# A four-layer fused image kernel: constants generated on the chip, regrouped bilinear sums, and key spreads and zone casts at other places

## The diff under test

Constants: the identity is made by GpSimd (a memset and an `affine_select`), the head, query, quarter and channel masks by VectorE from it and by memsets, instead of two DMA loads (`consts`, `ident`). The value masks' zeroing moves from GpSimd to VectorE.

Attention: the lower spreads of row 0's second half of keys move ahead of the first block on VectorE; the two spreads of row 1 that VectorE did between blocks go to GpSimd, as do the two casts of the zone masks, ahead of the blocks. GpSimd copies the identity for both rows at the start.

Convolution layer: GpSimd's weight preparation waits until the staged copies are done.

Deformable layer: the corner products are added to the column product before one multiplication by `cols`, which replaces the multiplication of `down` and `up` by `cols` on GpSimd; the second half's y offsets and the sigmoid mask are spread by DMA instead of TensorE; the halo above is written by ScalarE; the third chunk is copied out by ScalarE alone; VectorE makes all difference images ahead of all sums; the last product is `row` instead of `above`; nine warming matmuls instead of 14; the group statistics use fewer small operations.

```diff
-            sp.dma_start(keep["consts"][:, :], d["consts"]).then_inc(s["consts_loaded"], 16)
-            sp.dma_start(ident[:, :], d["ident"]).then_inc(s["id_loaded"], 16)
+            for r in range(NROW):
+                sp.dma_start(xw[:, r, :], d["xw"][:, r, :]).then_inc(xw_part[r], 16)
             sp.dma_start(wqk[:, :], d["wqk"]).then_inc(s["w_loaded"], 16)
+            sp.dma_start(zones_in[:, :], d["zones"]).then_inc(s["zones_loaded"], 16)
+            sp.dma_start(zone_keys_in[:, :, :], d["zone_keys"]).then_inc(s["zones_loaded"], 16)
...
-        SPREAD_AT = {3: 0, 5: 1}
-        VECTOR_SPREAD_AT = {4: 2, 5: 3}
+        SPREAD_AT = {3: 0, 4: 1, 5: 2, 6: 3}
-        POOL_HEADS = ((2, 3), range(NH))
+        POOL_HEADS = ((1, 2, 3), range(NH))
...
# GpSimd, start
+            nc.gpsimd.memset(ones[:, :], 1.0).then_inc(s["ones_set"], 1)
+            nc.gpsimd.affine_select(ident[:, :], ones[:, :], [[-1, P]], ALU.is_equal, 0.0, base=0, channel_multiplier=1)\
+                .then_inc(s["id_ready"], 1)
...
+            for r in range(NROW):
+                for p in range(2):
+                    set_identity(nc.gpsimd.tensor_copy, r, p, s["eye_pool"])
+            pool.wait_ge(s["zones_loaded"], 32)
+            nc.gpsimd.tensor_copy(zones[0:NZONE, :], zones_in[:, :]).then_inc(s["zones_ready"], 1)
+            nc.gpsimd.tensor_copy(zone_keys[0:NZONE, :, :], zone_keys_in[:, :, :]).then_inc(s["zones_ready"], 1)
...
# VectorE, start
+            for b in range(NQ):
+                nc.vector.memset(qmask[C * b:C * b + C, b % 2:b % 2 + 1], SCALE).then_inc(s["masks_set"], 1)
+            for r in range(NROW):
+                nc.vector.memset(Vm[r][:, :, :], 0.0).then_inc(s["v_zero"], 1)
+            dve.wait_ge(s["id_ready"], 1)
+            nc.vector.tensor_reduce(keep["quarter"][:, :], ident..., AX_X, ALU.add).then_inc(s["masks_set"], 1)
+            nc.vector.tensor_reduce(keep["per_channel"][:, :], ident..., AX_X, ALU.add).then_inc(s["channel_sums"], 1)
+            nc.vector.tensor_copy(keep["channel"]..., keep["per_channel"]....broadcast_to([P, NQ, C])).then_inc(s["channel_ready"], 1)
+            nc.vector.tensor_reduce(head_mask[:, :], keep["per_channel"]..., AX_X, ALU.add).then_inc(s["masks_set"], 1)
...
             spread_part(0, 0, range(NH))
             spread_part(0, 1, [h for h in range(NH) if h not in POOL_HEADS[0]])
+            spread_part(1, 0, range(NH))
...
-                    if n == 1:
-                        spread_part(1, 0, range(NH))
-                        dve.wait_ge(s["zones_zero"], 2)
-                        dve.wait_ge(s["zones_loaded"], 32)
-                        nc.vector.tensor_copy(zones[0:NZONE, :], zones_in[:, :]).then_inc(s["zones_ready"], 1)
-                        nc.vector.tensor_copy(zone_keys[0:NZONE, :, :], zone_keys_in[:, :, :]).then_inc(s["zones_ready"], 1)
-                    if r == 0 and w in VECTOR_SPREAD_AT:
-                        dve.wait_ge(s["k_copied"], 3)
-                        spread(1, KEY_BANKS[2], slice(0, TOK), PARTS[1][0], VECTOR_SPREAD_AT[w])
...
# convolution layer, GpSimd
-            pool.wait_ge(s["fv_ready"], len(FIELDS))
+            copied(pool, len(CHUNKS))
             prepare_late(nc, pool, keep)
...
# deformable layer, GpSimd
-            corners(0)
-            ...
+            TT(sums[0][:, :], sums[0][:, :], lifted[0][:, :], ALU.add).then_inc(s["corners_joined"], 1)
+            TT(sums[0][:, :], sums[0][:, :], cols[0][:, :], ALU.mult).then_inc(s["cols_applied"], 1)
+            TT(fields[:, :], base[0][:, :], ridge[0][:, :], ALU.add).then_inc(s["fields_ready"], 1)
# SyncE
+            line = tanh[1][OWN + HEAD_Y:C * (NQ - 1) + OWN + HEAD_Y + 1:C, :].rearrange("q (o n) -> q o n", o=1)
+            sp.dma_start(spread_y[:, :], line.broadcast_to([NQ, C, CH])).then_inc(s["ty_moved"], 16)
+            for u in range(NCH):
+                sp.wait_ge(s["head_ready"], 2 + 2 * u)
+                for b in range(NQ):
+                    row = C * b + OWN + HEAD_MASK
+                    line = sig[u][row:row + 1, :].rearrange("q (o n) -> q o n", o=1)
+                    sp.dma_start(own_mask[C * b + OWN * u:C * b + OWN * (u + 1), :], line.broadcast_to([1, OWN, CH])).then_inc(s["mask_moved"], 16)
# VectorE
             column_steps(0)
             row_steps(0)
             corner_steps(0)
+            column_steps(1)
+            corner_steps(1)
+            row_steps(1)
+            cross(0)            # crossed = below * down
+            add_column(0)       # sums = column + crossed
+            lift(0)             # lifted = above * up
+            TT(ridge[0][:, :], bank("row", 0), rows_[0][:, :], ALU.mult).then_inc(s["row_used"], 1)
+            cross(1)
+            add_column(1)
+            add_pixel(0)        # base = pixel * vecs + sums
+            lift(1)
+            TT(sums[1][:, :], sums[1][:, :], lifted[1][:, :], ALU.add).then_inc(s["joined_here"], 1)
+            TT(sums[1][:, :], sums[1][:, :], cols[1][:, :], ALU.mult).then_inc(s["applied_here"], 1)
+            add_pixel(1)
+            for i, part in enumerate(HALVES):
+                dve.wait_ge(s["last_done"], i + 1)
+                TT(ridge[1][:, part], banks[LAST[i]][:, part], rows_[1][:, part], ALU.mult).then_inc(s["row_used"], 1)
# TensorE
-            keep_warm(nc, banks[5], ident[:, :], 14)
+            keep_warm(nc, banks[5], ident[:, :], 9)
...
-            spread(DY, tanh[1], banks[TY][:, :]).then_inc(s["ty_done"], 1)
-            pe.wait_ge(s["parts_ready"], 3)
-            spread(DX, tanh[1], banks[TX][:, :]).then_inc(s["tx_done"], 1)
+            spread(DX, tanh[1], banks[TX[1]][:, :]).then_inc(s["tx_done"], 1)
             products("below", 0); products("above", 0); products("column", 1)   # shortened, with their waits
-            mask: two spreads of sig; row 1; below 1; above 1 in two halves
+            below 1; above 1 (waits below_used 1); row 1 in two halves (waits column_used 1, row_used 1)
             for i in range(len(HALVES)):
-                sum_fields(0, i)                 # fields of u = 0
+                sum_fields(1, base[1], i, first=True)
+            for i in range(len(HALVES)):
+                sum_fields(0, fields, i)
             for i in range(len(HALVES)):
-                sum_fields(1, i)
+                pe.wait_ge(s["row_used"], 2 + i)
+                sum_fields(1, ridge[1], i, last=True).then_inc(s["summed"], 1)
```

More of the change, by code:

```diff
@@ L1160, in deform_layer @@
         sums = [mem.sb(f"sums{u}", [P, CH]) for u in range(NCH)]
-        terms = [mem.sb(f"term{i}", [P, CH]) for i in range(5)]
-        V = [mem.sb(f"fields{u}", [P, CH]) for u in range(NCH)]
+        spread_y = mem.sb("spread_y", [P, CH])
+        crossed, lifted, ridge, base = ([mem.sb(f"{n}{u}", [P, CH]) for u in range(NCH)] for n in ("crossed", "lifted", "ridge", "base"))
+        fields = mem.sb("fields", [P, CH])
         y, relu = mem.sb("y3", [P, CH]), mem.sb("relu3", [P, CH])
         ystats = mem.sb("ystats", [P, NCH, 6])
-        gv, gw = mem.sb("gv", [P, 4]), mem.sb("gw", [P, 5])
+        gv, gw = mem.sb("gv", [P, 2]), mem.sb("gw", [P, 5])
         groot, primed = mem.sb("groot", [P, 1]), mem.sb("primed", [P, 1])
         banks = [mem.bank(f"b3{i}", [P, CH]) for i in range(8)]
-        group_sums = banks[0][:, 0:4]
+        group_sums = banks[5][:, 0:2]
         names = ("halo_above halo_below xn_ready staged copied_act copied_dve xd_ready yd_ready xyd_ready pixel_done column_done row_done below_done above_done "
-                 "head_ready ty_done tx_done mask_done cols_ready parts_ready mask_ready corner_parts first_terms joined first_summed second_terms "
-                 "last_done folded summed masked y_stats group group_mm group_a biased relu res out").split()
+                 "head_ready ty_done tx_done ty_moved mask_moved cols_ready parts_ready below_used column_used above_used row_used pixel_used "
+                 "corners_joined cols_applied joined_here applied_here fields_ready last_done summed masked y_stats group group_mm group_a biased relu res out").split()
         s = {n: mem.sem("l3_" + n) for n in names}
@@ L1188, in shifted, with copied @@
             return slice(part.start + by, part.stop + by)
+        def copied(eng, chunks):
+            eng.wait_ge(s["copied_act"], sum(map(len, ACT_QUARTERS[0:chunks])))
+            eng.wait_ge(s["copied_dve"], sum(map(len, DVE_QUARTERS[0:chunks])))
         @block.gpsimd
         def _(pool):
[L1192 to L1202, removed]
-            corners(0)
[L1205 to L1212, removed]
+            TT = nc.gpsimd.tensor_tensor
+            pool.wait_ge(s["column_used"], 1)
+            pool.wait_ge(s["above_used"], 1)
+            TT(sums[0][:, :], sums[0][:, :], lifted[0][:, :], ALU.add).then_inc(s["corners_joined"], 1)
+            pool.wait_ge(s["cols_ready"], 1)
+            pool.wait_ge(s["corners_joined"], 1)
```

(116 more changed lines are left out.)

155 lines of the change are left out of this document (65 added, 90 removed).

## What the kernel has to compute

```
# layer 0: q, k, v from 1x1 projections, heads of 8 channels, windows of 64 tokens
attn = softmax(q @ k^T * SCALE + bias_table[rel_pos] + shift_mask)
x    = x + proj(attn @ v)
# layer 3: an offset head and bilinear samples at offset places
dy, dx, m = conv3x3(xn, w_head)           # tanh(dy), tanh(dx) * 0.25; sigmoid(m)
sample = corner(y0, x0, (1-fy)(1-fx)) + corner(y0, x0+1, (1-fy)fx)
       + corner(y0+1, x0, fy(1-fx))   + corner(y0+1, x0+1, fy fx)
y   = groupnorm(sum over taps of w_dcn * sample * m)
x   = x + relu(y)
```

## Where the time went without the edit

| what | value |
|---|---|
| median of 3 runs | 175.2 us (174.94 to 187.61) |
| the profiled execution | 174.83 us |
| its span, slowest core | 173.0 us (cores 169.0 to 173.0) |
| PE busy | 152.6 us, 88% |
| DVE (VectorE) busy | 119.6 us, 69% |
| ACT (ScalarE) busy | 80.6 us, 47% |
| POOL (GpSimd) busy | 49.2 us, 28% |

### One profiled run, no edit

The page is one execution under the profiler, slowest core; times in us unless marked ns, Lnnn a source line. Parts: engine busy times, 40 slices in busy tenths (PEclk is TensorE's granted clock), DMA queues, the critical chain, the costliest instruction groups (busy, mean ns, idle before and its releaser), DMA issues. The chain is left out here.

```text
span 173.0 us, 3735 instructions; the slowest of 8 cores (169.0 to 173.0 us)
## 1 busy us (share of the span) xinstructions
PE 152.6 (88%) x1495; PEld 96.7 (56%) x1495; DVE 119.6 (69%) x250; ACT 80.6 (47%) x169; POOL 49.2 (28%) x54
## 2 busy tenths in 40 slices
PE   7479869699999988899999799999979999999940
PEld 7466546376776785543578476676778232232420
DVE  1444999959999378573678324534566999998973
ACT  3059847997676725543314553353004655506001
POOL 6427345643548103000000000000004006399500
PEclk9966969999999999999999999999999999999996
DMA  4999950000000000000000000000000100000001
GB/s 141 194 212 224 220 161 2 6 2 0 4 0 0 4 0 0 4 4 0 4 2 0 0 4 0 4 0 0 4 2 5 31 0 4 0 0 0 4 2 61
DMA packets 5670, 5.64 MB, mean 33 GB/s; under 512 B 1160, under 2 KB 5070, under 8 KB 5652
## 3 DMA queue, kind: packets, MB, share of 16 engines
q1 hardware_dynamic: 5652, 5.39, 14.0%
HBM read 5.00 MB, written 0.26 MB: 30 GB/s over the span
## 5 line engine op out<-in xcount | busy, mean ns | idle before, releaser
L651 PE MATMUL S<-RK,LQ 128*128 128x256 f32 x64 | 19.6, 432 | 3.1 <-DVE D L427 2.0
L367 POOL TENSOR_TENSOR E<-E,inv 128x512 f32<-128x512 f32 x15 | 15.6, 1044 | 16.6 <-DVE inv L437 16.6
L1195 POOL TENSOR_SCALAR pad<-x,rstd,shift 32x64 f32<-32x64 f32 x3 | 1.7, 579 | 61.3 <-DVE shift L172 61.1
L651 PEld LDWEIGHTS S<-RK,LQ 128*128 128x128 f32 x64 | 11.9, 208 | 8.3 <-issue 5.6
L914 PE MATMUL acc<-xs,w1s 96*32 96x256 f32 (+1 forms) x216 | 15.9, 451 | 0.3 <-DVE xs L803 0.3
L1042 ACT ACTIVATE z<-b2y,bias 128x138 f32<-128x138 f32 x32 | 9.4, 377 | 12.7 <-PE b2y L1079 12.6
L1006 DVE COPY g<-b2g 74x512 f32<-74x512 f32 x8 | 5.5, 687 | 14.1 <-PE b2g L1099 14.1
L422 DVE TENSOR_REDUCE mx<-S 128x8 f32<-128x512 f32 x16 | 10.9, 680 | 4.7 <-PE S L651 2.4
L530 ACT ACTIVATE E<-D 128x512 f32<-128x512 f32 x16 | 10.1, 630 | 5.3 <-DVE D L427 5.1
L914 PEld LDWEIGHTS acc<-xs,w1s 96*32 96x32 f32 x216 | 6.9, 110 | 9.2 <-issue 5.4
L182 ACT ACTIVATE root<-mv,eps 128x1 f32<-128x1 f32 x4 | 1.2, 294 | 22.6 <-DVE mv L168 22.6
(11 more groups left out here) (220 smaller groups left out, 333.7 us busy)
## 6 DMA issues: line engine op xcount, KB each, us to landing
RK<-in_biasr SPq DMA_DIRECT2D x8, 256.0 KB, 7.9
xw<-in_xw SPq DMA_DIRECT2D x2, 256.0 KB, 3.8
x<-in_x SPq DMA_DIRECT2D x1, 512.0 KB, 12.2
pick<-in_pick SPq DMA_DIRECT2D x1, 256.0 KB
out<-y SPq DMA_DIRECT2D x2, 128.0 KB, 1.9
w3p<-in_w3p SPq DMA_DIRECT2D x1, 192.0 KB
w3m<-in_w3m SPq DMA_DIRECT2D x1, 192.0 KB
wqk<-in_wqk SPq DMA_DIRECT2D x1, 128.0 KB, 4.8
```

The source lines that it names most:

```text
L367: nc.gpsimd.tensor_tensor(per_group(E[i % NW]), per_group(E[i % NW]), spread_out(inv[i % 2]), ALU.mult)\
L651: last = nc.tensor.matmul(bank, LQ[r][p][:, w, :, :].rearrange("p b q -> p (b q)"), RK[r][p][:, w, :], start=True, stop=mask is None)
```

## Expected

It took VectorE to bound the attention blocks and TensorE the deformable layer; start 0.6 + attention 3.3 + deformable layer 2.4 + group statistics 0.3 = 6.6 us gave 168.6 us, range 165.8 to 171.8 in 8 cases of 10.

## On the chip

Change in run time: -3.2%.

The changed kernel takes 169.6 us (median, 168.5 to 171.7) against 175.1 us before: ratio 0.968, 95% interval 0.963 to 0.974, so 4.6 to 6.5 us less. 168.6 us was forecast.

What follows compares the result with a forecast made beforehand.

Steps and rivals of the forecast that it cites:

- VectorE bounds the attention blocks, and 3.3 us of its work leave the path: Attention blocks: VectorE is the limit; key spreads fit its idle time, zone casts and two wider spreads leave it, 3.3 us.
- GpSimd's four spreads as a danger: Attention blocks: GpSimd's four wide spreads hold them up; half of the strongest way to no gain, about 173 us.
- The last layer: TensorE product after product, 2.4 us sooner to the masked product: Deformable layer: TensorE runs product after product; masked product some 2.4 us sooner from the last term on, staging included.
- 1.0 for the staging: Deformable layer's start: ScalarE writing halo and five fewer warming matmuls let staging begin about 1.0 us sooner.
- 2.9 for the spreads: Deformable layer: three of four spreads go to DMA, taking 2.9 us off TensorE.
- 1.2 back for a product in two narrow halves: Deformable layer: the product in two narrow halves is one of three packs instead of two, costing about 1.2 us.
- less to do behind the last product: End of deformable layer: VectorE has less work there, since the additions go into the fold; no separate size given.
- the danger that the forecast named: Deformable layer: VectorE's difference images (some 16 us) ahead of every sum hold back banks and last product; time about 173 us.
- Group statistics, 0.3 us: Group statistics: fewer small operations give 0.3 us.
- The start, 0.6 us: Start: input halves no longer share the queue with constants; statistics' placing perhaps 0.6 us sooner, VectorE's new work fitting its wait.
- the convolution layer's later preparation: Convolution layer: GpSimd's later weight preparation was taken as worth nothing.

## Review

### Why the forecast of 168.6 us came near, and which terms of it were off

The change made the kernel 5.5 us faster (175.1 to 169.6 us). The main cause is the attention layer, in which VectorE has less to do between its windows: with that part alone the kernel took 171.4 us against 174.5, ratio 0.982 (0.978 to 0.986). The last layer alone gave 173.4 us, ratio 0.993 (0.990 to 0.996). The forecast had the order of the parts right and the total near (6.6 us, of them 3.3 in the attention blocks), but two of its terms were too large by 1.3 us each, and smaller gains that it didn't have made up for part of that. That much of its nearness is luck.

**VectorE bounds the attention blocks, and 3.3 us of its work leave the path.** Right for the first row of windows: from the first maximum to that of window 7 it takes 12.2 instead of 15.7 us (mean of 8 cores), 3.5 us less. Off at its end. The second row's first scores wait for all key spreads. With VectorE out of the way, ScalarE's last spread (28.24 us) and GpSimd's (28.37 us) bound them (scores at 28.57 us, core 1), and the stretch over the boundary grew from 7.4 to 8.9 us. So 2.0 of 3.3 us stayed. With two of the spreads put back on VectorE the boundary took 7.4 to 7.7 us again, the sum over both stretches was not longer (20.7 to 21.0 instead of 20.9 to 21.3 us), and the kernel took 169.3 us. What paid was the 1.64 us of spreads put into VectorE's idle time ahead of its first maximum and the zone casts; the two wide spreads, 0.69 us each on VectorE in the kernel before, gave nothing. The forecast's figures for the parts, up to 0.8 us for each of these two among them, add up to as much as 3.8 us (1.64 + 0.54 + 2 x 0.8) and a small cast; it took 3.3 of it without saying how. It also named GpSimd's four spreads as a danger to these blocks. GpSimd's was indeed the last to end, by 0.13 us, but with only two of them on GpSimd the boundary came no sooner, as ScalarE had to be waited for.

**The clock at that boundary.** Not forecast. On 3 of 8 cores of the profiled execution TensorE's granted clock was down to half behind the idle time at the boundary, and the same four matmuls took 2.05 instead of 1.10 us; such a core loses 1.66 us, which is nearly all that it had gained there. With five warming matmuls in the gap no core fell, each took 8.8 us over the boundary, and the kernel took 169.0 us; the link to the gap is likely, not proven.

**The last layer: TensorE product after product, 2.4 us sooner to the masked product.** This is the step that failed in its kind. TensorE did more than was forecast: in the profiled executions its last product ends 30.2 us behind the layer's statistics (158.12 - 127.90) instead of 33.8 (163.23 - 129.46), 3.6 us sooner, where the forecast's terms come to 2.7 us (1.0 for the staging, 2.9 for the spreads, 1.2 back for a product in two narrow halves). The 1.2 us didn't come: the `row` product took 2.77 us in two halves and 2.79 us in one piece. The staging gave 0.65 instead of 1.0 us (statistics to first staging matmul, 2.64 instead of 3.29 us), since ScalarE's three halo pieces take 0.44 us each, one behind the other.

What the forecast lacked lies behind TensorE. It counted VectorE as having less to do behind the last product, and put no price on what the fold needs first. From the end of the last product to the masked product it is now 4.15 us (158.12 to 162.27) and was 1.75 (163.23 to 164.98), 2.4 us more, so the masked product came only 1.15 us sooner, on every core. Seven operations of VectorE, 5.8 us in all, lie between the second half's `below` product (153.86) and `base` (159.63), and TensorE idles 1.65 us before it can fold, that is add up the terms in the last matmuls. That VectorE bounds the layer there is shown: 0.6 us of the chain is one addition that takes 1.30 instead of 0.69 us beside GpSimd's, and with GpSimd's addition left out the layer was shorter by 0.59 us. Whether another order of the seven would be shorter wasn't tried. It is not the danger that the forecast named, that VectorE makes all difference images ahead of all sums and so holds up the products: the last image was done at 149.91 us, VectorE then waited 1.37 us for `below`, and TensorE didn't wait for it before the fold.

**Group statistics, 0.3 us.** Half of it: 5.41 instead of 5.57 us from the masked product to the end. There are two operations less, but the root with a bias takes 0.29 instead of 0.20 us, and the one new operation ahead of the matmul (0.22 us) takes as long as the two that overlapped in its place.

**The start, 0.6 us.** Near in size, 0.4 to 0.5 us on the mean: the first aggregate starts at 7.94 us before and at 7.5 us over 40 cores of the five kernels with the new start. The mechanism was another. The forecast let VectorE's new small work fit into its wait for the input. But that work ends at 4.57 us, and on 33 of the 40 cores VectorE then didn't wait for the second half of the input: its own work sets the start, and the placing behind it takes 0.77 instead of 0.21 us on most cores and ends just behind GpSimd's identity copies (6.7 us). So most cores start the aggregate at 7.29 us. Late starts got rare: above 8.4 us in 8 of 16 cores with the old start, in 2 of 48 with the new. Two unused loads put back into the queue delayed the second half of the input to 5.4 to 5.9 us on 6 of 8 cores but brought no late start back, so what made them late stays open.

**Not in the forecast.** It took the convolution layer's later preparation as nothing; it gave 0.15 us (28.0 instead of 28.16 us; 28.18 us with GpSimd's old wait beside the new attention layer, on the cores whose granted clock stayed full there). And 0.33 us came at the end of the filter layer, whose code is the same: TensorE waits 0.60 instead of 0.93 us for its sequencer at the block's change.

**The sum.** 0.45 + 2.0 + 0.15 + 0.33 + 1.15 + 0.16 = 4.2 us on a core without the fall of the clock. The mean of the cores' spans fell by 4.3 us, from 170.8 us (19 executions of the kernel before) to 166.5 us (three of the changed one), although the falls of the clock should take some 0.5 us of it back (an estimate: 10 of 32 cores at 1.66 us). So the mean fell by about 0.6 us more than these terms give. The stretch from the first aggregate to the first maximum may hold 0.2 of it: 7.0 us over the six kernels with the new start, 7.2 over the two with the old, with 6.2 to 8.3 us on single cores. The rest is open. The time is that of the slowest core, and it lay 1.75 us above that mean before and 1.0 us after: another 0.75 us. Together 5.1 us, inside the interval of 4.6 to 6.5 us. That the slowest core gained by the rarer late starts fits, but no run shows it by itself.

### What to carry to other kernels

When work leaves the engine that bounds a stage, look for the next place where all engines meet: there the gain is cut to that of the second slowest, here ScalarE, and putting work on a third engine buys nothing more. Count the chain of small operations behind the product that is needed last on its own, because an engine with little work can still end the stage by its order. And read the slowest core beside the mean: here a fall of TensorE's clock cost about one core in three 1.7 us, and a page of a core that it spared doesn't show it.

### What the runs showed of the hardware

- Two cores with identical schedules until 28.57 us went apart there, one at granted clock 1.00 and one at 0.51 for about 3 us, after an idle time of 1.15 us that followed one of 0.72 us.
- On cores 4 to 7 of four kernels the granted clock was down to 0.81 for some 4 to 6 us of the convolution layer; it fell while TensorE was busy without a break, and cost 0.5 to 1.1 us a core.
- The same block's first matmul waited 0.93 or 0.60 us for TensorE's sequencer, constant over the cores of a kernel, depending on code of another layer.
- A VectorE addition of two tiles in SBUF that started beside a GpSimd addition took 1.30 us instead of 0.69, while VectorE operations with one input in PSUM kept 0.68 to 0.69 us beside GpSimd's additions.
- Making the 128 x 128 identity on GpSimd from ones (`affine_select`) took 0.29 us, and spreading the mask by eight small DMAs kept SyncE's queue issuing for 9.9 us; neither ends a wait on the path.
